# Weight loads on ScalarE's queue, a Newton root on GpSimd, and expert-ordered ranks in an attention and mixture-of-experts kernel

## The diff under test

Six things are done at once.
(1) The seven loads of expert and shared weights move from SyncE's queue to ScalarE's, each at a timetable place of its own with a wait of its own.
(2) The first norm's root is no longer ScalarE's Sqrt. VectorE makes a first guess by integer arithmetic on the bits, and GpSimd makes three Newton steps, 14 small instructions per batch, ahead of the same four row operations.
(3) For the last batch, each token's two ranks are exchanged so that the lower-numbered expert is its first; the four fetches of first rows then wait for all tiles but the last, and the four fetches of second rows for all. The first rows are added as they come.
(4) The shared expert's chunks stand at other places (all within the first 16 iterations after the loop, against three near the end), and its hidden halves are made by ScalarE and VectorE in place of GpSimd.
(5) From tile 24 on, the gate and up products alternate between two PSUM banks.
(6) Nearly every place in the timetables is set anew; the last routing steps come one or two iterations earlier.

```diff
-LATE_CHUNKS_AT = (-2, -2, -1, -1, 0, 1, 2, 3, 4, 33, 35, 37)
-DOWN_AT = {0: (3, 5, 7, 9), 1: (11, 13, 15, 17), 2: (31, 32, 34, 36), 3: (38, 39, 40, 41)}
-FETCH_AT = range(34, 34 + NT - TILES)
-COMBINE_LAG = 3
+WEIGHT_LOADS = {('w_load', 0): (12, 13), ('w_load', 1): (12, 8), ('w_load', 2): (13, 0), ('w_load', 3): (13, 15), ...}
+CHUNKS_AT = (-3, -2, -2, -2, -1, 0, 0, 1, 4, 9, 10, 12)
+DOWN_AT = {0: (2, 3, 4, 5), 1: (8, 10, 12, 13), 2: (15, 16, 18, 19), 3: (21, 24, 28, 33)}
+GU_FROM = 24
+FETCH_AT = range(33, 33 + NT - TILES)
+COMBINE_LAG = 2
...
+        if k == NR:
+            order += [("fetch_first", n) for n in range(NT - TILES, NT)]
...
-    order += [("fetch", n) for n in range(NT - TILES, NT)]
-    order += [("late_sqrt", 0)] + [("norm", n) for n in range(NT - TILES)]
-    for n in range(NT - TILES, NT):
-        order += [("combine", n), ("late_sqrt", n), ("norm", n)]
+    order += [("fetch_last", n) for n in range(NT - TILES, NT)]
+    order += [("late_root", 0), ("scales", 0)] + [("norm", n) for n in range(NT - TILES)]
+    order += [("combine_first", n) for n in range(NT - TILES, NT)]
+    for n in range(NT - TILES, NT + 2):
+        order += [("combine_last", n), ("late_root", n)] if n < NT else []
...
+        def gu_bank(j):
+            return banks[7] if j >= GU_FROM and j % 2 else banks[0]
...
-                if i == NG - 4:
-                    sp.wait_ge(ready, TURN[("memory", B - 1)] + 1)
...
-                    load_routed(2)
-                if i == NG - 3:
-                    sp.wait_ge(w_low, w_count(1))
-                    load_routed(3)
-                if i == NG - 2:
-                    for w in (4, 5):
-                        sp.wait_ge(w_low, w_count(w - 2))
-                        load_routed(w)
...
+            def load_weights(w):
+                if w == 0:
+                    for t in range(2):
+                        act.wait_ge(split3[t], HC * B)
+                    act.wait_ge(feat_ready, 2 * B)
+                    nc.scalar.dma_start(w_raw[:, 0:4 * FS].rearrange("p (c f) -> p c f", c=HC),
+                                        wguT[:, E * GU:FALL].rearrange("(c p) f -> p c f", p=P)).then_inc(ld_w[0], 16)
...
+                elif w < 6:
+                    if w == 2:
+                        act.wait_ge(ready, TURN[("memory", B - 1)] + 1)
+                    else:
+                        act.wait_ge(w_low, w_count((0, 2, 3)[w - 3]))
+                    c, half = divmod(w - 2, 2)
+                    nc.scalar.dma_start(w_raw[:, WRAW[w]:WRAW[w] + 4 * GU], wguT[c * P:(c + 1) * P, half * 4 * GU:(half + 1) * 4 * GU])\
+                        .then_inc(ld_w[w], 16)
...
                 if name == "ln_apply":
-                    pool.wait_ge(scaled, b + 1)
...
+                    pool.wait_ge(guessed, b + 1)
+                    v, y = std[:, 0, tiles_of(b)], std[:, 1, tiles_of(b)]
+                    for _ in range(3):
+                        link(nc.gpsimd.tensor_tensor(newton[:], y, y, ALU.mult))
+                        link(nc.gpsimd.tensor_tensor(newton[:], newton[:], v, ALU.mult))
+                        link(nc.gpsimd.tensor_scalar(newton[:], newton[:], -0.5, 1.5, ALU.mult, ALU.add))
+                        link(nc.gpsimd.tensor_tensor(y, y, newton[:], ALU.mult))
...
-                if name == "ln_sqrt":
-                    after_turn(act, ("wo1", b))
-                    act.wait_ge(init_v, 1)
-                    nc.scalar.activation(std[:, 0, tiles_of(b)], mv[:, tiles_of(b), 1], ACT.Sqrt, bias=eps_sb[:, 0:1])\
-                        .then_inc(std_ready, 1)
...
+                if name == "fetch_first":
+                    fetch(b, 0, NR - 1)
+                if name == "fetch_last":
+                    fetch(b, 1, NR)
...
-                nc.gpsimd.tensor_copy(hid[n][0:R, 0, :], hfull[n % 2][0:R, :]).then_inc(hid_high, 1)
-                pool.wait_ge(hid_high, n + 1)
-                nc.gpsimd.tensor_tensor(hid[n][0:R, 1, :], hfull[n % 2][0:R, :], hid[n][0:R, 0, :], ALU.subtract).then_inc(hid_low, 1)
...
+                nc.scalar.activation(hid[n][0:R, 0, :], hfull[n % 2][0:R, :], ACT.Copy).then_inc(hid_high, 1)
...
+                nc.vector.tensor_tensor(hid[n][0:R, 1, :], hfull[n % 2][0:R, :], hid[n][0:R, 0, :], ALU.subtract).then_inc(hid_low, 1)
...
+            def by_expert(r):
+                N = tokens_of(r)
+                swap = rs[:, 5, N]
+                link(nc.vector.tensor_tensor(swap, rs[:, 0, N], rs[:, 1, N], ALU.is_lt))
+                for pair, diff, turn in ((rt[:, 2:4, N, :], rt[:, 0, N, :], across(swap)), (cw[:, :, N], rs[:, 6, N], swap)):
+                    link(nc.vector.tensor_tensor(diff, pair[:, 1], pair[:, 0], ALU.subtract))
+                    link(nc.vector.tensor_tensor(diff, diff, turn, ALU.mult))
+                    link(nc.vector.tensor_tensor(pair[:, 0], pair[:, 0], diff, ALU.add))
+                    link(nc.vector.tensor_tensor(pair[:, 1], pair[:, 1], diff, ALU.subtract))
...
+                if name == "ln_guess":
+                    t = tiles_of(b)
+                    bits = [std[:, k, t].bitcast(I32) for k in range(2)]
+                    dve.wait_ge(taken_v, nth(("wo1", b)))
+                    link(nc.vector.tensor_scalar(std[:, 0, t], mv[:, t, 1], EPS, None, ALU.add))
+                    link(nc.vector.tensor_scalar(bits[1], bits[0], 1, None, ALU.logical_shift_right))
+                    nc.vector.tensor_scalar(bits[1], bits[1], -1.0, float(0x5F3759DF), ALU.mult, ALU.add).then_inc(guessed, 1)
```

More of the change, by code:

```diff
@@ L121 @@
 )
[L122 to L134, removed]
@@ L157 @@
[L157 to L166, removed]
@@ L167 @@
[L167 to L170, removed]
-DOWN_AT = {0: (3, 5, 7, 9), 1: (11, 13, 15, 17), 2: (31, 32, 34, 36), 3: (38, 39, 40, 41)}
-LATE_CHUNKS_AT = (-2, -2, -1, -1, 0, 1, 2, 3, 4, 33, 35, 37)
-FETCH_AT = range(34, 34 + NT - TILES)
-COMBINE_LAG = 3
-def after_loop():
-    order = [("w_high", (len(WPIECES) - 1, p)) for p in range(WPIECES[-1])]
-    for k in range(-2, NR + 2):
-        order += [("w_low", (len(WPIECES) - 1, k + 2))] if k + 2 < WPIECES[-1] else []
+PROJECT_FIRST = {'feat_q': (3, 4), 'resid_q.1': (3, 2), 'split2_q.1': (3, 8), 'split3_q.1': (3, 8), 'resid_k.1': (4, 2), 'exp_k': (3, 15), 'relu_k': (4, 8), 'feat_k': (4, 4), 'split2_k.1': (4, 10), 'split3_k.1': (4, 13), 'kt0': (5, 1), 'kt1': (5, 1), 'memory': (5, 1), 'mem0': (5, 4), 'mem1': (5, 6), 'mem2': (5, 9), 'mem3': (5, 15)}
@@ new lines @@
+FINISH = {'ct0': (0, 11), 'ct1': (0, 13), 'wo0': (0, 13), 'wo1': (1, 5), 'ln_guess': (1, 7), 'ln_apply': (1, 7), 'xt0': (1, 12), 'x_high0': (1, 14), 'xt1': (1, 15), 'x_high1': (3, 2), 'logits': (3, 12)}
+FINISH_THIRD = {'ct0': (0, 14), 'ct1': (0, 13), 'wo0': (1, 0), 'wo1': (1, 1), 'ln_guess': (1, 4), 'ln_apply': (1, 9), 'xt0': (1, 13), 'x_high0': (1, 15), 'xt1': (1, 13), 'logits': (2, 1), 'x_high1': (2, 6)}
+LAST_FINISH = {-1: ('ot',), 0: ('ct0',), 1: ('ct1',), 2: ('wo0',), 3: ('wo1', 'ln_guess', 'ln_apply'), 6: ('xt0',), 7: ('xt1', 'x_high0', 'x_high1'), 8: ('logits',)}
@@ new lines @@
+MAXT = (1, 2)
+GROUP = {'o_out': (1, 2), 'ot': (1, 9)}
+WEIGHTS = {('w_high', 0): ((13, 6), (13, 8)), ('w_low', 0): ((13, 8), (13, 13)), ('w_high', 1): ((13, 12),), ('w_low', 1): ((13, 14),), ('w_high', 2): ((14, 0), (14, 1)), ('w_low', 2): ((14, 1), (14, 3)), ('w_high', 3): ((14, 4), (14, 5)), ('w_low', 3): ((14, 10), (14, 12)), ('w_high', 4): ((14, 12), (14, 14)), ('w_low', 4): ((14, 14), (15, 0)), ('w_high', 5): ((15, 2), (15, 4)), ('w_low', 5): ((15, 5), (15, 7))}
+WEIGHT_LOADS = {('w_load', 0): (12, 13), ('w_load', 1): (12, 8), ('w_load', 2): (13, 0), ('w_load', 3): (13, 15), ('w_load', 4): (14, 7), ('w_load', 5): (15, 0), ('w_load', 6): (16, 0)}
@@ new lines @@
+PROJECTION_WEIGHTS = {('pw_high', 0): (-1, 13), ('pw_low', 0): (0, 10), ('pw_high', 1): (0, 14), ('pw_low', 1): (3, 2), ('pw_high', 2): (3, 7), ('pw_low', 2): (3, 11)}
+ROUTING = {('centre', 0): (16, 1), ('expert_exp', 0): (16, 2), ('weigh', 0): (16, 2), ('top0', 0): (16, 7), ('top1', 0): (16, 9), ('shares', 0): (16, 9), ('pos', 0): (16, 11), ('bases', 0): (16, 12), ('experts', 0): (16, 13), ('picked', 0): (17, 7), ('slots', 0): (17, 7), ('hi_hot', 0): (17, 11), ('lo_hot0', 0): (17, 14), ('lo_hot1', 0): (17, 14), ('lo_hot2', 0): (17, 14)}
@@ new lines @@
+LAST_ROUTING = {8: ('centre', 'expert_exp'), 11: ('weigh',), 12: ('top0',), 13: ('top1',), 14: ('shares',), 15: ('pos',), 16: ('bases',), 17: ('experts', 'picked'), 18: ('slots',), 20: ('hi_hot',), 21: ('lo_hot0',), 22: ('idx',)}
+LEAD = 3
+CHUNKS_AT = (-3, -2, -2, -2, -1, 0, 0, 1, 4, 9, 10, 12)
[3 more added lines that the diff above has]
+COMBINE_LAG = 2
+def after_loop():
+    order = []
+    last = len(WPIECES) - 1
+    for k in range(-LEAD, NR + 2):
+        for n, at in enumerate(CHUNKS_AT):
+            if at == k:
+                order += [("shared_gate", n), ("shared_up", n)]
+            if at == k and n > 0 and CHUNKS_AT[n - 1] >= k - 1:
```

(164 more changed lines are left out.)

60 lines of the change are left out of this document (7 added, 53 removed), and 15 rows, old and new, of tables (PROJECT, PROJECT_SECOND).

## The computation

```python
x = layernorm(x + attn(x))        # 16 heads: softmax attention mixed per head by sigmoid(gate) with a
                                  # linear attention whose features are elu(k) + 1 and elu(q) + 1;
                                  # q and k are rotated (cos, sin); the result goes through Wo
scores = softmax(x @ gate_weight.T)            # 8 experts
w, idx = top_k(scores, 2); w = w / (sum(w) + 1e-20)
y  = sum over the 2 chosen experts of w * ((silu(x @ w_gate[e].T) * (x @ w_up[e].T)) @ w_down[e].T)   # F = 176
y += (silu(x @ sw_gate.T) * (x @ sw_up.T)) @ sw_down.T                                                 # 352 wide
out = layernorm(x + y)
def layernorm(x): return (x - mean) / sqrt(var + 1e-5)
```

## Where the time went without the edit

| | before |
| --- | --- |
| median of 3 executions | 518.28 us (518.24 to 519.9) |
| the profiled execution: its own time / its span | 516.85 us / 514.7 us |
| TensorE busy (PE) | 442.4 us (86% of the span) |
| VectorE busy (DVE) | 363.4 us (71%) |
| ScalarE busy (ACT) | 307.6 us (60%) |
| GpSimd busy (POOL) | 240.4 us (47%) |
| chain that ended last | PE 59%, DVE 14%, POOL 7%, DMA 6%, ACT 5%, issue 5%, SPq 3% |
| table loads on ScalarE | 13, of which 4 at L1044 and 3 at L1136, 1.283 us each |

### Profiler output for the unedited kernel

The page is one execution under the profiler, slowest core; times in us unless marked ns, Lnnn a source line. Parts: engine busy times, 40 slices in busy tenths (PEclk is TensorE's granted clock), DMA queues, the critical chain, the costliest instruction groups (busy, mean ns, idle before and its releaser), DMA issues.

```text
span 514.7 us, 8881 instructions
## 1 busy us (share of the span) xinstructions
PE 442.4 (86%) x2690; PEld 237.6 (46%) x2690; DVE 363.4 (71%) x839; ACT 307.6 (60%) x629; POOL 240.4 (47%) x260
## 2 busy tenths in 40 slices
PE   5479899999999999997898888798999999997820
PEld 2225343534445535343334332355687866775610
DVE  1878988677886878987795979273446674445985
ACT  0624798588896788873775868532646455442451
POOL 6128943377154881531120430683753343378752
PEclk9859999999999999999797999799999999998965
DMA  5999090900716407129412230200223344334555
GB/s 195 113 124 288 3 120 6 123 5 12 83 32 91 77 1 91 34 41 174 150 37 79 70 86 2 70 25 31 83 76 94 101 120 111 100 99 117 138 142 182
DMA packets 37039, 45.30 MB, mean 88 GB/s; under 512 B 6155, under 2 KB 32363, under 8 KB 36907
## 3 DMA queue, kind: packets, MB, share of 16 engines
q1 hardware_dynamic: 33251, 34.51, 32.9%
q0 software_dynamic: 3744, 10.23, 8.1%
HBM read 21.72 MB, written 10.22 MB: 62 GB/s over the span
## 4 chain that ended last, share of the span: by engine, by line
PE 59%; DVE 14%; POOL 7%; DMA 6%; ACT 5%; issue 5%; SPq 3%; POOLq 0%; ACTq 0%; DVEq 0%
PE bank L812 8%; PE bank L920 8%; PE bank L855 7%; PE bank L938 7%; PE bank L777 5%; PE bank L880 5%; PE bank L828 3%; PE bank L657 3%; DMA linear<-wguT 3%; DVE mx L1635 2%; PE bank L741 2%; SPq L564 2%; PE bank L652 2%; POOL work L1209 2%; PE bank L840 2%
## 5 line engine op out<-in xcount | busy, mean ns | idle before, releaser
L1635 DVE TENSOR_REDUCE mx<-bank 128x1 f32<-128x512 f32 x256 | 164.4, 682 | 32.4 <-PE bank L920 31.7
L1136 ACT ACTIVATE probs_w<-bank 128x512 f32<-128x512 f32 x256 | 143.5, 598 | 46.8 <-PE bank L938 46.5
L920 PE MATMUL bank<-stack 96*128 96x512 bf16 x256 | 98.3, 398 | 11.8 <-DMA stack<-work 10.4
L938 PE MATMUL bank<-stack 99*128 99x512 bf16 x256 | 97.1, 389 | 13.1 <-ACT probs_w L1136 12.4
L812 PE MATMUL bank<-probs_w,v_sb 128*32 128x512 f32 x512 | 70.8, 626 | 0.0
L920 PEld LDWEIGHTS bank<-stack 96*128 96x128 bf16 x256 | 25.7, 101 | 69.6 <-DVE mx L1635 37.1
L855 PE MATMUL bank<-work,stack 128*128 x276 | 49.5, 316 | 4.5 <-DVE stack L1525 2.7
L1009 ACT ACTIVATE stack<-bank 128x176 f32<-128x176 f32 x46 | 14.6, 317 | 59.0 <-PE bank L855 59.0
L938 PEld LDWEIGHTS bank<-stack 99*128 99x128 bf16 x256 | 24.9, 99 | 52.3 <-ACT probs_w L1136 40.4
L1237 POOL CAST mpart<-mneg 16x128 bf16<-16x128 f32 x16 | 4.5, 280 | 83.0 <-DVE mneg L1311 83.0
L880 PE MATMUL bank<-probs_w,stack 88*128 x276 | 38.4, 276 | 0.9 <-DVE stack L1531 0.9
(11 more groups left out here) (184 smaller groups left out, 806.7 us busy)
## 6 DMA issues: line engine op xcount, KB each, us to landing
stack<-work SPq DMA_DIRECT2D x96, 128.0 KB, 5.6
y_rows<-stack SPq DMA_DIRECT2D x46, 128.0 KB, 2.5
linear<-wguT SPq DMA_DIRECT2D x5, 704.0 KB, 6.2
xT_sb<-xT SPq DMA_DIRECT2D x4, 512.0 KB, 7.7
x_sb<-x SPq DMA_DIRECT2D x1, 2048.0 KB, 15.6
x_rows<-x_sb SPq DMA_DIRECT2D x4, 512.0 KB, 5.4
out<-x_sb SPq DMA_DIRECT2D x16, 128.0 KB, 3.1
linear<-wdT SPq DMA_DIRECT2D x1, 1408.0 KB
```

The source lines that it names most:

```text
L920: nc.tensor.matmul(banks[max_bank(n)][:, :], qk[0:KS, 0, i % RING, h, t * P:(t + 1) * P], qk[0:KS, 1, i % RING, h, :], start=True, stop=Tr ...
L938: nc.tensor.matmul(banks[bank][:, :], qk[0:KS + 3, 1, j % RING, h, t * P:(t + 1) * P], qk[0:KS + 3, 0, j % RING, h, :], start=True, stop=T ...
L1136: nc.scalar.activation(probs[:, n % 8, :], banks[score_bank(n)][:, :], ACT.Exp, scale=SCALE)\
L1635: nc.vector.tensor_reduce(mx[:, i % 2, h * TILES + t:h * TILES + t + 1], banks[max_bank(n)][:, :], AX_X, ALU.max)\
```

## A guess before measuring

TensorE was taken to bound most of the kernel, busy 442.4 of 514.7 us, with gains in its idle stretches. The terms 7 + 2 - 2 + 1 + 2 + 2 = 12 us took 518.3 to 506 us, range 498 to 514.

## On the chip

Run time went down by 1.4%.

The changed kernel takes 511.19 us (median of 4 runs, 510.61 to 512.43); the kernel before took 518.26 us beside it. The ratio is 0.9862, with a 95% interval of 0.9833 to 0.9891: 7.1 us less. The profiled execution took 512.43 us with a span of 510.6 us, so its rows stand 4.1 us under those of before.

What follows compares the result with a forecast made beforehand.

Steps and rivals of the forecast that it cites:

- Loads issued earlier, from a queue of their own, land before they are needed: Weight loads, 240 to 250 and 270 to 280 us: earlier issue ends ScalarE's waits; 7 of 8.4 us idle won.
- Tables that leave: First norm's root in the loop: Sqrt tables and returns to Exp leave, 2 us won; Newton steps give 2 us back.
- Shared chunks in the gap behind the loop: End of the loop, where TensorE works 5.91 of 10 us: an earlier start of the shared chunks fills perhaps 1 us.
- The routed tiles: From 460 to 480 us, TensorE idle for 2.6 us: earlier chunks and the second PSUM bank should win 2 us.
- The tail: After the last store: four of eight fetches start about a tile earlier, their rows added ahead; 2 us won.
- The strongest way to a slower time: ScalarE's new DMA issues: two stalls like 5.8 us, plus Newton steps, gains not arriving: 522 us; chance of slower 0.06.

## Looking back

### Why the time fell by 7 us and not by 12

The main cause: two reorderings, each tried alone, are worth 8.7 and 4.4 us, and the new queue gives 5.9 us back. The later places of the weight splits, made alone in the kernel before, took it to 509.57 us, 8.7 us less. The earlier chunks of the shared expert, with the new opening of the list behind the loop, are worth 4.4 us: put back to their old places they left 515.59 us in place of 511.19. The weight loads on ScalarE's queue cost 5.9 us: put back on SyncE's queue they left 505.31 us. 8.7 + 4.4 - 5.9 = 7.2 us, beside 7.1 measured, but that closeness is luck. The parts were measured in different kernels and on different chips, and each ratio is known to one and a half to four us only. Taken by the ratios to the kernel before on the same chip they are 10.6, 3.9 and 5.4 us, which makes 9.1. The signs are not luck: the intervals of the ratios with the queue or the chunks undone do not touch the changed kernel's, and that with the splits alone moved, 0.9722 to 0.9869, lies under 1.

Point by point, as the prediction had it:

- *Loads issued earlier, from a queue of their own, land before they are needed: 7 us.* This step failed, though the idle time that it counted was real and recoverable. It took ScalarE's wait for a load to be a matter of the queue. It was one of the place where ScalarE comes for it: with the splits moved to their new places, the first four units later, and nothing else changed, the 5.9 us wait shrank to 1.8 and the kernel took 509.57 us. Nor was the load that the first split needs earlier on the new queue: it was issued 241.5 us into the span, against 235.3 in the kernel before, and took 10.3 us to land, against 8.7 with the changed kernel's loads back on SyncE's queue. The cost fell on the copies of split halves on SyncE's queue, issued mostly ahead of that load: the slowest of the twelve ahead of the split took 13.6 us in place of 7.7. The first split waits for those too, so ScalarE stood 6.2 us, the exponentials behind it, TensorE behind them. With the first split five to six units later still and the loads left on ScalarE's queue, the wait fell to 1.0 us and the time to 505.26 us: the cost of the queue is that wait. A gain of the queue is not shown, for with the loads on SyncE's queue and the splits where the change puts them it was 505.31 us. The Trainium skill, page "DMA: Bandwidth & Descriptors", section "Issuing engines are not separate DMA queues", says that transfers run on the same 16 engines and interleave whichever engine started them; the traces agree (248 to 292 GB/s with both mixed, against 125 GB/s and then 387 GB/s in turn).
- *Tables that leave, 2 us, against Newton steps, 2 us.* The net of nought could not be told from the measured one: with Sqrt back the kernel took 512.67 us against 511.19, and the interval of its ratio (0.9815 to 0.9957) holds the changed kernel's. The sizes were both too small: TensorE waits 5.0 us in all for norm rows behind the Newton chain (14 instructions in 4.0 us per batch), and with Sqrt it waits 15.7 us for exponentials in place of 7.5. The prediction put the price on the last batch's way to its routing; it fell on the three earlier batches, inside the loop.
- *Shared chunks in the gap behind the loop: 1 us.* Right in kind, too small by far: 4.4 us, with the new opening of the list behind the loop, which was not tried apart. The prediction looked at 10 us of that gap; it goes on for 35, of which TensorE worked 30.97 with the old places and 35.00 with the new.
- *The routed tiles, 2 us.* Not shown. From 460 to 480 us TensorE now has 5.0 us idle in place of 2.6, and in the last 60 us VectorE stands 9.9 us for fetched rows where it stood 1.6. GpSimd issues an indirect DMA each 1.25 us there, with little between. The second PSUM bank, the hidden halves moved off GpSimd and the shorter lag of the combine were not tried alone.
- *The tail, 2 us.* About right by the trace, 1.9 us (18.8 us against 20.7 with the old fetches), but the whole time does not show it: 510.77 us with the old fetches against 511.19.
- *The strongest way to a slower time: two stalls at ScalarE's new DMA issues for buffers still in use.* The stall came, and one of that size, but not at an issue: the issues took 0.33 to 0.55 us each, and the wait was at the split that reads what they bring, for the copies. The 522 us named for it does not follow from its terms: 518.3 and two stalls of 5.8 and 2 us of Newton steps make 532.

The forecast of 506 us stood on a gain that the queue did not bring and missed one of nearly the same size from the splits' new places, which it had not looked at among the many places that moved. That 511 us lies in its range is in part luck, since these two misses nearly cancel.

One thing stays open: in the kernel before with only the splits moved, the loop took 281.8 us, 9.2 less than in the kernel before, but in the changed kernel with its first splits later still it took 288.2 us. The stretch behind the loop was 6.3 us longer in the first (173.2 against 166.9). So other new places cost some 6 us in the loop and won as much behind it, of which the chunks and the opening are a part; which places did it was not tried, and that the splits are worth 8.7 us inside the changed kernel is not shown.

### What to carry to other kernels

When an in-order engine waits for a transfer, look first at when it comes for it: moving the consumer a few units later can win what a faster transfer cannot. Before a load gets a queue of its own, list what is in flight on the others and who waits for that; here the engines were full, and a transfer on the other queue paid for it. A many-part change that measures as a small gain may be large gains less a large loss: undo each part alone, also those that look like the sure ones.

### What the runs showed of the hardware

With the transfer engines full (share 1.0 or more), copies of the split halves from SBUF into `stack` moved about 125 GB/s and the weight loads from DRAM 381 to 387 GB/s, three times as much: the 12 copies of 128 KB ahead of the first split, 1.57 MB, are 12.6 us at that rate.

In the changed kernel TensorE had no work from 252 to 257.4 us; its granted clock was 0.82 from 252 to 256 us and 0.50, that is 1.2 GHz, in the next 4 us. A score product on the chain took 0.43 us there and 0.22 us at 262.33 us, at clock 1.00. The kernel with the loads on SyncE's queue had a mean granted clock of 0.968, the changed one 0.950.

Two changes of ScalarE's table with a Sqrt between them took 2.9 us in the kernel before: a load from 286.19 us, 1.28 us long, another from 287.80 us, and the next exponential at 289.10 us. The Trainium skill, page "ScalarE: Activation LUTs", section "What ACT_TABLE_LOAD costs", gives 1283 ns for a load, as here, and about 1380 ns of drain with each; this trace has no such gap.
